# Half of the score matrix masked by VectorE straight from PSUM, the other half evacuated by ScalarE

### Which function is being tuned?

```python
x = x + attn(layernorm(x), Wq, Wk, Wv, Wo)
x = x + einsum('bsi,oi->bso', layernorm(x), sign(weight))

def attn(x, Wq, Wk, Wv, Wo):               # 16 heads of 64
    q, k, v = x @ Wq.T, x @ Wk.T, x @ Wv.T  # split into heads
    q, k = rope(q, k)
    q, k = elu(q) + 1, elu(k) + 1
    def step(carry, qkv):                   # over the tokens
        K_sum, KV = carry
        K_sum = K_sum + k_t
        KV = KV + k_t[..., :, None] * v_t[..., None, :]
        num = einsum('bhd,bhde->bhe', q_t, KV)
        den = maximum(einsum('bhd,bhd->bh', q_t, K_sum), 1e-6)
        return (K_sum, KV), num / den[..., None]
    ...
    return Y @ Wo.T
```

### What does the change do?

`evict_A` copies only banks 0 and 1 (one pair) to SBUF. VectorE multiplies banks 2 and 3 by the mask straight out of PSUM into the second half of `Asb`, as soon as that pair of scores is done, and then masks the first half in SBUF in place as before. `v_mask` now counts two steps per chunk and `a_A` two instead of four. `outputs` writes its first results into banks 2 and 3 once VectorE has read them, and takes the half that is masked first (b = 2, 3) ahead of the other.

```diff
             def outputs(c, late=None):
                 ...
-                pe.wait_ge(a_A, 4 * (c + 1))
+                pe.wait_ge(v_mask, 2 * c + 1)
                 ...
-                pe.wait_ge(v_mask, c + 1)
-                for b in range(4):
+                pe.wait_ge(v_mask, 2 * c + 2)
+                for b in (2, 3, 0, 1):
...
             scores(5, (a_k, 14))
             wo_proj(1)
-            pe.wait_ge(a_A, 24)
+            pe.wait_ge(a_A, 12)
...
-                pe.wait_ge(a_A, 4 * i)
+                pe.wait_ge(a_A, 2 * i)
                 ffn(i - 7)
...
-            pe.wait_ge(a_A, 4 * N - 2)
+            pe.wait_ge(a_A, 2 * N)
             ffn(N - 6)
...
             def causal(c):
                 if c == 0:
                     ve.wait_ge(s_t["mask"], 16)
-                ve.wait_ge(a_A, 4 * (c + 1))
+                else:
+                    ve.wait_ge(p_Y, c)
                 av = Asb[:].rearrange("p (h t) -> p h t", t=128)
-                ve.tensor_tensor(out=av, in0=av,
-                                 in1=maskt[:].unsqueeze(1).broadcast_to([128, H, 128]),
+                half = maskt[:].unsqueeze(1).broadcast_to([128, H // 2, 128])
+                ve.wait_ge(p_A, 2 * c + 1 + pairs_of_A(c).index(1))
+                ve.tensor_tensor(out=av[:, 8:16, :],
+                                 in0=R[:, 2 * 512:4 * 512].rearrange("p (h t) -> p h t", t=128),
+                                 in1=half, op=ALU.mult).then_inc(v_mask, 1)
+                ve.wait_ge(a_A, 2 * (c + 1))
+                ve.tensor_tensor(out=av[:, 0:8, :], in0=av[:, 0:8, :], in1=half,
                                  op=ALU.mult).then_inc(v_mask, 1)
...
             def evict_A(c):
                 if c > 0:
                     ac.wait_ge(p_Y, c)
-                for n, g in enumerate(pairs_of_A(c)):
-                    ac.wait_ge(p_A, 2 * c + n + 1)
-                    for b in (2 * g, 2 * g + 1):
-                        ac.copy(Asb[:, b * 512:(b + 1) * 512], bank(b)).then_inc(a_A, 1)
+                ac.wait_ge(p_A, 2 * c + 1 + pairs_of_A(c).index(0))
+                for b in range(2):
+                    ac.copy(Asb[:, b * 512:(b + 1) * 512], bank(b)).then_inc(a_A, 1)
```

### Where does the old version spend its time?

The page is one execution under the profiler, slowest core; times in us unless marked ns, Lnnn a source line. Parts: engine busy times, 40 slices in busy tenths (PEclk is TensorE's granted clock), DMA queues, the critical chain, the costliest instruction groups (busy, mean ns, idle before and its releaser), DMA issues.

```text
span 689.1 us, 13780 instructions; the slowest of 8 cores (679.0 to 689.1 us)
## 1 busy us (share of the span) xinstructions
PE 640.2 (93%) x4666; PEld 305.5 (44%) x4666; DVE 467.6 (68%) x696; ACT 356.8 (52%) x571; POOL 63.1 (9%) x115
## 2 busy tenths in 40 slices
PE   3799879899999999999999999999999899999892
PEld 1345434344444444444444444444444344444340
DVE  4149667777777778777767778777777577767460
ACT  3338656766544555556544555556544355544130
POOL 7110010000000000000000000000000000000000
PEclk9999989999999999999999999999999899999997
DMA  8999989937778775776987866666999665656432
GB/s 173 176 178 194 193 144 192 163 58 144 168 169 161 124 174 129 144 129 157 166 169 134 180 135 140 142 141 145 164 168 111 135 122 114 134 123 146 131 84 84
DMA packets 179220, 100.58 MB, mean 146 GB/s; under 512 B 161744, under 2 KB 162000, under 8 KB 179152
## 3 DMA queue, kind: packets, MB, share of 16 engines
q1 hardware_dynamic: 160608, 41.50, 39.6%
q0 software_dynamic: 18544, 58.20, 33.9%
HBM read 53.81 MB, written 16.78 MB: 102 GB/s over the span
## 4 chain that ended last, share of the span: by engine, by line
PE 77%; DMA 9%; DVE 4%; ACT 3%; issue 3%; SPq 2%; DVEq 0%; POOL 0%; ACTq 0%; POOLq 0%
PE R L174 67%; DMA wk<-wkT 3%; PE R L243 3%; PE R L300 2%; DMA kT<-phi 2%; PE R L292 2%; PE kva L270 1%; DMA lnBT<-lnB 1%; PE R L217 1%; SPq L991 1%; DVE bn L506 1%; DMA YT<-Ysb 1%; DMA lnAT<-lnA 1%; ACT qk L800 1%; DVE bn L515 1%
## 5 line engine op out<-in xcount | busy, mean ns | idle before, releaser
L174 PE MATMUL R<-wo,YT 128*128 128x512 bf16 x480 | 112.5, 389 | 0.1
L174 PE MATMUL R<-wv,lnAT 128*128 128x512 bf16 x464 | 107.1, 385 | 0.0
L174 PE MATMUL R<-wq,lnAT 128*128 128x512 bf16 x464 | 105.1, 380 | 0.0
L174 PE MATMUL R<-wk,lnAT 128*128 128x512 bf16 x464 | 104.9, 379 | 0.0
L174 PE MATMUL R<-wf,lnBT 128*128 128x512 bf16 x432 | 99.3, 384 | 3.4 <-DMA lnBT<-lnB 3.4
L560 DVE TENSOR_TENSOR rot<-qk,tabS_s 128x2048 bf16<-128x2048 bf16 x32 | 39.2, 1225 | 63.7 <-ACT qk L785 63.4
L818 ACT CAST Asb<-R 128x512 bf16<-128x512 f32 x128 | 65.9, 611 | 10.2 <-PE R L243 10.2
L174 PEld LDWEIGHTS R<-wo,YT 128*128 128x128 bf16 x480 | 45.8, 100 | 56.2 <-issue 5.6
L174 PEld LDWEIGHTS R<-wv,lnAT 128*128 128x128 bf16 x464 | 45.8, 99 | 56.0 <-issue 3.1
L779 ACT CAST qk<-R 128x512 bf16<-128x512 f32 x64 | 36.8, 588 | 65.2 <-PE R L174 59.7
L174 PEld LDWEIGHTS R<-wk,lnAT 128*128 128x128 bf16 x464 | 45.2, 98 | 54.1
(11 more groups left out here) (102 smaller groups left out, 691.7 us busy)
## 6 DMA issues: line engine op xcount, KB each, us to landing
xs<-x POOLq DMA_DIRECT2D x30, 512.0 KB, 7.6
xr<-x POOLq DMA_DIRECT2D x29, 512.0 KB, 4.5
out<-xr POOLq DMA_DIRECT2D x29, 512.0 KB, 5.4
wq<-wqT POOLq DMA_DIRECT2D x4, 512.0 KB, 16.3
wk<-wkT POOLq DMA_DIRECT2D x4, 512.0 KB, 24.9
wv<-wvT POOLq DMA_DIRECT2D x4, 512.0 KB, 34.6
wo<-woT POOLq DMA_DIRECT2D x4, 512.0 KB, 45.8
wf<-wfT POOLq DMA_DIRECT2D x4, 512.0 KB, 45.5
```

Source lines behind the costliest of these rows:

```text
L174: m = pe.matmul(bank(b), lhs[:, k, :], w[:, k * D + half * 512:k * D + half * 512 + 512], start=(k == 0), stop=(k == 7))
```

### How long did it take before?

| | us |
|---|---|
| time, median of 3 runs | 688.11 (686.11 to 688.52) |
| the profiled execution's own time | 690.91 |
| span of its slowest core (core 4) | 689.1 |
| spans of the eight cores | 679.0 to 689.1 |
| TensorE (PE) busy on core 4 | 640.2 (93%) |
| VectorE (DVE) busy | 467.6 (68%) |
| ScalarE (ACT) busy | 356.8 (52%) |
| GpSimd (POOL) busy | 63.1 (9%) |

### What was predicted before the run?

TensorE was taken to bound the long middle, so nothing changes there; chunk 4's waits in the start add 0.5 us, chunk 0's delay being mostly absorbed, giving 688.6 us, range 684.5 to 693.0.

### Faster or slower?

The kernel now needs 0.53% less time.

The changed kernel takes 684.42 us (median), the kernel before 688.11 us in the same rounds: a ratio of 0.9947, 95% interval 0.9922 to 0.9971, so about 3.7 us or 0.5% faster. The prediction was 688.6 us (684.5 to 693.0) with no change as the likeliest case. The time lies just under the range.

What follows compares the result with a forecast made beforehand.

Steps and rivals of the forecast that it cites:

- the sum: Whole kernel: only the hand-ordered start counts, where waits grow; +0.5 us in all, about 688.6 us.
- The step that failed: Middle chunk: masking would end about 305.4, still 2.9 us ahead of the products with the state, so no loss or gain.
- The waits of chunk 4: Hand-ordered start: TensorE's waits for the first residual (0.46 us) and the division (2.66 us) grow by about 0.5 us together.
- The delay forecast for chunk 0: Hand-ordered start: a delay behind chunk 0's mask, 0.6 us at most, mostly taken up by TensorE's later waits for transposes.
- The rival: Start: ScalarE's 1.22 us and the earlier mask shorten the 2.66 us wait, TensorE keeps its clock; 683.5 us; faster: 0.17.
- ScalarE's gain: Each chunk: ScalarE loses two of its four 128x512 evictions, 2 x 0.611 = 1.22 us.
- The size of the cost on VectorE: Each chunk: masks of 1.224 and 0.61 us replace one of 1.218; about 0.62 us more, 20 us over 32 chunks.

### Why was the prediction wrong?

The main cause: where the sum had 0.5 us more, the kernel became 3.7 us faster, because the long iterations in the middle vanished. Before, 8 of 184 iterations (23 on each of 8 cores, in one execution) took over 19.5 us where the others take 19.36: in 7 the DMA transpose of k landed so late that the next scores waited 0.3 to 3.8 us for it, and one followed on such a wait at a lower clock. After the change there was none. With the new mask only from chunk 6 on, the kernel took 0.9943 of the time before (interval 0.9919 to 0.9967), as much as the whole change, 0.9947; with the new mask only in chunks 0 to 5 it took 0.9987 (0.9956 to 1.0018).

- The step that failed is that in a middle chunk, with TensorE busy and the masks done in time, nothing is lost or gained. It was read from a stretch of 250 us in which TensorE was busy for 249.96, and from one clean iteration. Both were read rightly, and for such iterations the forecast held: the new masks end 2.9 us ahead of their use. But the slowest core sets the time, and between 400 and 640 us that core had a wait of 3.8 us for the transposed k, followed by an iteration at a mean granted clock of 0.88: 6.5 us lost in two iterations. The sum had no term for this wait: it was left as it was, and the change removed it.
- The lever was not the work taken from ScalarE but the work given to VectorE. With two of ScalarE's four evictions left out from chunk 6 on and VectorE as before, the kernel took 1.0013 of the time before (0.9991 to 1.0035) and had 17 long iterations; with VectorE alone made 0.68 us later by a needless mask, it took 0.9961 (0.9939 to 0.9984) and had 1.
- k is that late only in the company of large transfers. With the 512 KB store of the finished rows held back until the transposed q has landed, and with it the 512 KB load that GpSimd issues behind it, the kernel took 0.9943 (0.9916 to 0.9970), had no long iteration, and k landed 14.0 us behind the scores at the latest instead of 23.1. Which of the two transfers matters was not separated. The Trainium skill, "DMA: Bandwidth & Descriptors", section "Issuing engines are not separate DMA queues", says that transfers started by different engines run on the same 16 DMA engines and interleave; this run agrees.
- The waits of chunk 4 in the hand-ordered start were forecast to grow by 0.5 us together. They went from 0.46 to 0.47 and from 2.66 to 2.58 us on core 4. VectorE had to wait for TensorE between the mask and the second half of the residual in both kernels (0.20 and 0.16 us), so the mask did not set that end:

```profile
116.92 0.69 DVE L634 TENSOR_TENSOR xr<-R,xr 128x512 f32<-128x512 f32 x1 [0.20 <-PE R L174]
```

  before, and after:

```profile
114.07 0.69 DVE L640 TENSOR_TENSOR xr<-R,xr 128x512 f32<-128x512 f32 x1 [0.16 <-PE R L174]
```

  The delay forecast for chunk 0, 0.6 us, came: from its scores to those of chunk 1 it is 12.73 us instead of 12.13, and it was lost in later waits.
- The rival, that ScalarE's gain shortens the 2.66 us wait and TensorE keeps its clock, had nearly the right time, 683.5 us, for a wrong reason; that is luck. The wait hardly shrank. TensorE's wait of 4.6 us ahead of the scores of chunk 2 did shrink on core 4 (to 1.8, with a new one of 1.3 us ahead of it), but with the new mask in the start alone no gain can be told from none. With needless matmuls put into that wait in the old kernel the clock held, and from the scores of chunk 2 to those of chunk 3 it still took 11.7 us (11.5 without them).
- The size of the cost on VectorE was nearly right: 0.62 us per chunk forecast, 0.68 measured. The second mask takes 683 ns, and not half of the 1218 ns that twice the columns took. ScalarE's gain was put at 1.22 us per chunk and measured 0.98 in busy time, since the evictions overlap: 128 of 611 ns are 78.2 us, in 65.9 us of busy time before. Neither difference decides the outcome.

What stays open is why 0.68 us on VectorE does away with the late landings. It does not work by keeping k ahead of the store. The store is issued 9.0 us behind the scores in both kernels, and k usually at 8.4. With VectorE made later by the needless mask, k was issued behind the store in 32 of 184 iterations, and none of these was long; before it was 26, and 6 were long.

Something else goes with the late ones. In all 39 iterations in which the scores waited for k (7 before, 32 in the altered kernels), three things came together: the issue of q's transpose was stretched to between 1.8 and 2.3 us instead of 1.2, k was issued within 0.2 us of the store, and the DMA records show an instruction packet of 16 KB that starts 6.3 to 7.0 us behind the scores. Before, 37 of the 41 packets between 6 and 8.5 us behind the scores started by 7.05 us. After the change none of 37 did, the first at 7.28; with VectorE made later, 6 of 48 did. With the store and the loads held back, 33 of 36 still started by 7.05 us, and no k was late. So in these runs k came too late only where an early packet and the large transfers met. That VectorE's delay works through the packet fits this, but no run changed the packet alone.

### What carries over to other kernels?

Where the slowest of several cores is the metric, look at that core's rare waits as well as at its busy middle: count the iterations that are longer than the others, on all cores, before calling a stretch bound by one engine. A change of timing on an engine with room can make or remove such waits; when a gain has no term in the sum, test it with a delay that does no useful work. Here the direct remedy is to issue the large store, and the load behind it, only after the small transposes that the next scores need: in the old kernel that alone gained as much as the change (0.9943 and 0.9947).

### What was not expected of the hardware?

- In the same iteration of the two kernels, on the same core, the transpose of k, whose issue takes 1.3 us, landed 4.4 us after it with the 512 KB store 0.6 us behind, and 14.1 us after it with the store issued in the same moment. Not every issue beside the store is so late: 20 of the 26 behind it before held nothing up.
- After a wait of 3.8 us TensorE's mean granted clock over the next iteration was 0.88, and that iteration took 21.95 us instead of 19.36: the clock cost 2.6 us on top of the wait. Behind the shorter waits of the middle before (0.3 to 2.3 us) the next iteration kept the full clock and was not long. The length of the wait alone does not tell: in the kernel with two evictions left out, the iteration behind a wait of 1.84 us on core 6 had a mean clock of 0.92 and took 21.05 us, and behind one of 1.89 us on the same core it had the full clock and took 19.37.
- Making VectorE do more made the kernel faster by 0.4% (0.9961, interval 0.9939 to 0.9984).
